# Gated graph network: four matrix products walk their 512 columns in interleaved runs

## The diff under test

Four of the five products view the operand and the PSUM bank in another order of columns. The 512 columns are cut into two halves of 256, each half into runs, and the runs are taken from the first and the second half in turn. A run has 8 columns for `u3`, 2 for `w4`, 32 for `w3` and 128 for `w5` (`b` in the code is the number of runs in a half). Operand and bank are walked alike, so every column lands where it did. The product `u5`, the aggregation and the last slot's `w5` stay as they were.

```diff
+            def walk(m, columns):
+
+                if m == "u3":
+                    return columns.rearrange("p (a b c) -> p b a c", a=2, b=32)
+                if m == "w4":
+                    return columns.rearrange("p (a b c) -> p b a c", a=2, b=128)
+                if m == "w3":
+                    return columns.rearrange("p (a b c) -> p b a c", a=2, b=8)
+                if m == "w5":
+                    return columns.rearrange("p (a b c) -> p b a c", a=2, b=2)
+                return columns
+
             def product(bank, m, o, part_hi, part_lo, hi_ready, lo_ready, opens, closed):
                 rows_o = slice(P * o, P * (o + 1))
+                out = walk(m, bank[:])
                 for k in range(KC):
                     hi_ready(k)
-                    pe.matmul(bank[:], hi[m][:, k, rows_o], part_hi[:, k], start=opens and k == 0, stop=False,
+                    pe.matmul(out, hi[m][:, k, rows_o], walk(m, part_hi[:, k]), start=opens and k == 0, stop=False,
                               skip_group_check=True)
...
                 for k in range(KC):
                     lo_ready(k)
-                    mm = pe.matmul(bank[:], hi[m][:, k, rows_o], part_lo[:, k], start=False, stop=k == KC - 1,
+                    mm = pe.matmul(out, hi[m][:, k, rows_o], walk(m, part_lo[:, k]), start=False, stop=k == KC - 1,
                                    skip_group_check=True)
```

More of the change, by code:

```diff
@@ L732, in _ @@
         def _(pe):
+            def walk(m, columns):
[8 more added lines that the diff above has]
+                return columns
             def product(bank, m, o, part_hi, part_lo, hi_ready, lo_ready, opens, closed):
                 rows_o = slice(P * o, P * (o + 1))
+                out = walk(m, bank[:])
                 for k in range(KC):
                     hi_ready(k)
-                    pe.matmul(bank[:], hi[m][:, k, rows_o], part_hi[:, k], start=opens and k == 0, stop=False,
+                    pe.matmul(out, hi[m][:, k, rows_o], walk(m, part_hi[:, k]), start=opens and k == 0, stop=False,
                               skip_group_check=True)
-                    pe.matmul(bank[:], lo[m][:, k, rows_o], part_hi[:, k], start=False, stop=False,
+                    pe.matmul(out, lo[m][:, k, rows_o], walk(m, part_hi[:, k]), start=False, stop=False,
                               skip_group_check=True)
```

## What the kernel has to compute

```python
def gnn(x, in_mat, out_mat, ...):          # called with in_mat = out_mat = adj
    h = x
    for _ in range(3):
        a_in = jnp.einsum('nm,bmd->bnd', in_mat, h)
        a_out = jnp.einsum('nm,bmd->bnd', out_mat, h)
        av = jnp.concatenate([a_in, a_out], axis=-1)
        z = sigmoid(lin(av, w3_w, w3_b) + lin(h, u3_w, u3_b))
        r = sigmoid(lin(av, w4_w, w4_b) + lin(h, u3_w, u3_b))
        hv = tanh(lin(av, w5_w, w5_b) + lin(r * h, u5_w, u5_b))
        h = (1.0 - z) * h + z * hv
    return h

h = jnp.maximum(layernorm(x), 0.0)
x = x + gnn(h, adj, adj, ...)
```

## Baseline

| what | value |
|---|---|
| time, median of 3 runs | 828.31 us (828.17 to 829.64) |
| profiled execution, its own time | 829.69 us |
| span of the profiled execution | 827.9 us |
| TensorE matmul (PE) busy | 818.5 us, 99% of the span |
| TensorE weight load (PEld) busy | 685.0 us, 83% |
| VectorE (DVE) busy | 671.4 us, 81% |
| ScalarE (ACT) busy | 545.0 us, 66% |
| GpSimd (POOL) busy | 43.8 us, 5% |
| granted TensorE clock, mean | 0.998 of full speed |

### Profiler output for the unedited kernel

The page is one execution under the profiler, slowest core; times in us unless marked ns, Lnnn a source line. Parts: engine busy times, 40 slices in busy tenths (PEclk is TensorE's granted clock), DMA queues, the critical chain, the costliest instruction groups (busy, mean ns, idle before and its releaser), DMA issues.

```text
span 827.9 us, 12122 instructions
## 1 busy us (share of the span) xinstructions
PE 818.5 (99%) x4120; PEld 685.0 (83%) x4120; DVE 671.4 (81%) x1123; ACT 545.0 (66%) x938; POOL 43.8 (5%) x84
## 2 busy tenths in 40 slices
PE   8999999999999999999999999999999999999997
PEld 6788888888888888888888888888888888888886
DVE  6878888878888887888788887887888788887776
ACT  5767657666675766666776667665776667666664
POOL 4002000010001100011000110001100011000000
PEclk9999999999999999999999999999999999999999
DMA  4252353423442244423434334343343433433213
GB/s 166 75 154 77 102 149 107 125 76 111 149 135 86 77 125 152 127 76 101 136 117 127 101 95 135 115 124 109 106 127 101 129 124 102 127 87 108 86 51 102
DMA packets 71758, 92.75 MB, mean 112 GB/s; under 512 B 6592, under 2 KB 63168, under 8 KB 71744
## 3 DMA queue, kind: packets, MB, share of 16 engines
q1 hardware_dynamic: 70896, 91.12, 36.5%
q10 hardware_dynamic: 848, 1.44, 0.5%
HBM read 51.65 MB, written 40.89 MB: 112 GB/s over the span
## 4 chain that ended last, share of the span: by engine, by line
PE 95%; DVE 2%; ACT 1%; DMA 1%; issue 0%; SPq 0%; DVEq 0%
PE z_ps L743 11%; PE z_ps L737 11%; PE z_ps L739 11%; PE cand_ps L737 10%; PE cand_ps L743 10%; PE cand_ps L739 10%; PE r_ps L737 5%; PE r_ps L743 5%; PE r_ps L739 5%; PE agg_ps L764 5%; PE agg_ps L763 5%; PE agg_ps L767 5%; DMA x_in<-in_x_dram 1%; ACT h_rows L380 0%; ACT z_gate L422 0%
## 5 line engine op out<-in xcount | busy, mean ns | idle before, releaser
L414 ACT ACTIVATE r_gate<-r_gate,gate_bias 128x512 f32<-128x512 f32 x96 | 68.7, 724 | 105.3 <-DVE r_gate L568 105.3
L568 DVE TENSOR_TENSOR r_gate<-r_ps,shared 128x512 f32<-128x512 f32 x96 | 65.1, 685 | 53.8 <-PE r_ps L743 53.8
L404 ACT ACTIVATE agg_hi<-agg_ps 128x512 fp32r<-128x512 f32 x96 | 57.2, 598 | 65.7 <-PE agg_ps L767 65.7
L763 PE MATMUL agg_ps<-adj_hi,nat_hi 128*128 128x256 f32 x376 | 96.4, 280 | 0.0
L764 PE MATMUL agg_ps<-adj_lo,nat_hi 128*128 128x256 f32 x376 | 96.3, 279 | 0.0
L547 DVE TENSOR_TENSOR cand<-z_gate,cand 128x512 f32<-128x512 f32 x94 | 64.6, 688 | 30.1 <-ACT cand L398 30.1
L409 ACT ACTIVATE shared<-z_ps 128x512 f32<-128x512 f32 x96 | 57.1, 594 | 46.5 <-PE z_ps L743 46.5
L398 ACT ACTIVATE cand<-cand_ps,gate_bias 128x512 f32<-128x512 f32 x94 | 63.1, 690 | 34.8 <-PE cand_ps L743 34.8
L578 DVE TENSOR_TENSOR rh_lo<-r_gate,rh_hi 128x1024 fp32r<-128x1024 f32 x48 | 58.8, 1225 | 24.2 <-ACT rh_hi L418 23.7
L739 PE MATMUL z_ps<-state_hi,u_lo 128*128 128x512 f32 x192 | 76.1, 396 | 0.0
L739 PE MATMUL z_ps<-agg_hi,w_lo 128*128 128x512 f32 x192 | 76.0, 396 | 0.0
(11 more groups left out here) (136 smaller groups left out, 1854.5 us busy)
## 6 DMA issues: line engine op xcount, KB each, us to landing
h_scratch<-h_blocks SPq DMA_DIRECT2D x248, 128.0 KB, 2.4
h_rows<-h_scratch SPq DMA_DIRECT2D x47, 512.0 KB, 3.3
x_out<-in_x_dram SPq DMA_DIRECT2D x16, 512.0 KB, 4.5
x_in<-in_x_dram SPq DMA_DIRECT2D x15, 512.0 KB, 5.5
h_t<-h_scratch SPq DMA_DIRECT2D x15, 512.0 KB, 3.3
out_dram<-x_out SPq DMA_DIRECT2D x15, 512.0 KB, 3.0
rows_w<-in_L_gnn_w_w_dram SPq DMA_DIRECT2D x2, 512.0 KB, 8.3
x_in<-in_x_dram SPq DMA_DIRECT2D x2, 256.0 KB, 5.3
```

Source lines behind the costliest of these rows:

```text
L414: nc.scalar.activation(r_gate[:, c], r_gate[:, c], ACT.Sigmoid, bias=gate_bias[:, 1, c:c + 1]).then_inc(r_done, 1)
L568: nc.vector.tensor_tensor(r_gate[:, c], r_ps[c][:], shared[:, c], ALU.add).then_inc(r_pre_done, 1)
L763: pe.matmul(dst, nat_hi[s][:, rc, cols_d], hi["adj"][:, c], start=c == 0, stop=False)
```

## Expected

The prediction took TensorE to bound the kernel wherever the change acts. It added 2292 matmuls x 0 = 0 to the time before, giving 828.3 us, range 827.0 to 964.0.

## Measured

Run time went up by 7.4%.

The kernel took 889.59 us after the change (889.3 to 890.42) and 828.33 us before it (medians of four executions each), a ratio of 1.0739 with a 95% interval of 1.0726 to 1.0752. The growth is 61.3 us. The instruction count is the same, 12122, and the granted TensorE clock of the profiled execution is 0.998 in both.

What follows compares the result with a forecast made beforehand.

Steps and rivals of the forecast that it cites:

- TensorE sets the pace: From 60 to 800 us TensorE is busy for all 740 us, with VectorE at 608 us and ScalarE at 494 below it.
- the inference from the weight loads: Strided weight loads cost at most 0.5 ns more per column, about one more pass, taken as fitting reads in neighbour pairs.
- the term that the sum put at zero: 2292 permuted matmuls of u3, w4, w3 and w5 cost 0 extra each, as all four orders keep aligned pairs whole.
- reading in pairs of neighbours: TensorE reads neighbouring columns in pairs; a strided load wastes half of each, while whole aligned pairs lose nothing.
- The slower case that was named: In w4, cut-off pairs cost like strided loads: 576 matmuls at half rate, 134 us more, 963 us; chance 0.18.
- Small costs at each jump, some us in all: Jumps within the permuted products' runs of columns each cost a little, some us in all; chance 0.09.
- any jump halves the rate, as PSUM writes might: All 2292 permuted matmuls double in time: 535 us more, 1363 us; chance 0.1.

## Looking back

### Why the prediction was wrong: pairs of columns did not keep the reading rate

**Main cause.** The operand of `w4` is read in runs of two columns, and TensorE reads it at 329 ns per matmul of 512 columns instead of 233. With 576 such matmuls, all on the path that sets the end, that is 55 us. With `w4` alone put back in plain order the kernel took 834.52 us instead of 889.59, so 55.1 of the 61.3 us belong to it. Of the rest, 5.8 us lie in `u3`, in runs of eight, whose matmuls take 243 ns. Runs of 32 added about 1 ns per matmul, runs of 128 nothing. The reading is what costs: in a kernel that permuted only one side of each product, reads in runs of two took 330 and 335 ns per matmul, and writes in runs of two 233. Why a run of two takes 329 ns is not shown.

**What was right.** TensorE sets the pace: the other engines did not matter, and each nanosecond per matmul came through to the end. The starts of the matmuls in one slot give 55.2 us for `w4`, 5.8 for `u3`, 0.5 for `w3` and 0 for `w5` over the kernel, 61.5 us in all, beside 61.3 measured. The number of instructions and the clock (1.00 in both) stayed, and TensorE was busy for all 740 us from 60 to 800 us, as before.

**The step that failed** is the inference from the weight loads, and with it the term that the sum put at zero: 2292 matmuls at no cost each, where 61.5 us were measured. Loads of every second element took 198 to 211 ns where contiguous ones took 140 or 188, and the prediction read this as "reading in pairs of neighbours", so that whole aligned pairs would be free. (It put the extra cost of those loads at no more than 0.5 ns per column; that is the difference of the medians, 204 and 140 ns, over 128 columns, and the records farthest apart give 0.55.) For the moving operand, the one whose 512 columns a matmul reads, the price of every second column was indeed about that of one more pass: 453 ns instead of 233, or 0.43 ns more per column. But in a kernel that changed only the order of the reads, aligned pairs taken 16 bytes apart cost the same 453 ns, while runs of four taken 32 bytes apart took 234 ns. The shortest run read at full rate in these runs is four float32 columns, 16 bytes. Two rows of one strided pattern could not tell a unit of two from a unit of four.

**The slower case that was named** had the right product and the wrong size: `w4` at half the rate, 134 us, against 55 us measured. The 889.59 us lie inside the stated range, 827 to 964 us, only because the range reached up to this case. Half the rate is what pairs took when their other half came later: 452 ns per matmul when they were read from four quarters of the columns in turn, 456 ns from sixteen parts. In the change the other half of the 16 bytes is read two columns later, and a matmul took 329 ns. That some of the piece is still at hand then would fit these numbers; it is argued and not shown, since the length of the jumps changed too.

**The other slower cases.** Small costs at each jump, some us in all, did come about beside the main cause: they are the 6 us that were left with `w4` in plain order. That any jump halves the rate, as PSUM writes might, did not come about: the jumps between runs of 128 cost nothing. With a plain read, writing the bank in runs of two took 2.80 us for twelve matmuls, as in the kernel before, and in runs of eight 2.81 us; with a plain write, reading in runs of two took 3.96 us. The Trainium skill, "Advanced Engine Details and Errata", section "PSUM Cachelines", says that any non-contiguous pattern in PSUM significantly slows matmuls, and also that every two consecutive elements should be contiguous. The writes in runs of two and of eight differ from the first rule and keep the second; they slowed nothing, and the measurement decides for the orders tried. The Trainium skill, "Advanced Engine Details and Errata", section "SBUF Cachelines", states lines of 16 bytes, and that at least two hits on one are needed to absorb the latency. The 16 bytes agree with the runs here, as runs of four columns took 234 ns and pairs 453; two hits did not suffice, since pairs (453 ns) and one column of each 16 bytes (460 ns) cost nearly the same.

**What stays open.** Why whole runs that jump far cost a little (254 ns for runs of four from two halves, 280 from eight parts, 243 for runs of eight) while runs of four stepping 32 bytes do not (234); whether the 329 ns for pairs from two halves come from the early return to the same 16 bytes or from the length of the jumps; and writes in single columns, or in pairs that do not start on an even column, which were not tried.

### What to carry to other kernels

When TensorE sets the pace, lay out its moving operand so that float32 columns are read in runs of at least four: an order that breaks them nearly doubled a matmul here (453 ns instead of 233), with no wait of TensorE in the profile to show it. Runs of four were free only when they stepped 32 bytes; from two halves or eight parts in turn they took 254 and 280 ns. If an order must be permuted, the bank's side bore runs of two and eight here without cost, so try permuting the write and keep the read straight. Read such a loss from the distance between the starts of matmuls, not from their overlapping records.

### What the runs showed of the hardware that was not expected

- Reads in several passes that took one column, every second column, or two neighbours out of each 16 bytes took 453 to 460 ns per 512 columns, near twice the 233 of a straight read.
- Runs of two from two halves in turn took 329 to 335 ns, runs of two from four or sixteen parts 452 and 456 ns: where the read came back to the same 16 bytes after one other run, less than half of the loss remained. Whether the return is the reason is not shown.
- PSUM writes in runs of two columns, alternating between addresses 1 KB apart and in five of six matmuls adding to what the bank held, cost nothing: 2.80 us for twelve matmuls.
